# Products of two rows made together for the small q/k tiles, and attention rows that catch up by parts

### What is the reference?

```python
# x: (2, 192, 256, 256) float32, 8 heads
def _L0_conv_ref(x, qkv_w, dw_w, proj_w, temperature):
    qkv = jnp.einsum('oc,bchw->bohw', qkv_w, x)                  # 192 -> 576 channels
    qkv = depthwise 3x3 convolution of qkv with dw_w, 'SAME'
    q, k, v = jnp.split(qkv, 3, axis=1)
    q, k, v = (t.reshape(b, HEADS, c, -1) for t in (q, k, v))    # c = 192 rows of 24 channels x 8 chunks of 32 rows
    q, k = _l2norm(q), _l2norm(k)
    attn = softmax(einsum('bhcn,bhdn->bhcd', q, k) * temperature)
    out = einsum('bhcd,bhdn->bhcn', attn, v).reshape(b, c, h, w)
    return jnp.einsum('oc,bchw->bohw', proj_w, out)

x = x + _L0_conv_ref(_gn(x), ...)                                # _gn: group norm, 32 groups
```

### Which lines change?

In stage 1, ScalarE's two products of q0 and of k_rest were made in every step for the row three ahead. Now the odd steps make them for the row two ahead and for the row three ahead, and the even steps make none of these; k0 keeps its places. GpSimd's queue issues the adding DMAs in the matching order. The evictions of a step's first group (`groups[0]`), which an even step took for the odd step after it, are now taken at the start of every step. In stage 2 a row of attention consists of three parts (main, halves, projection); steps 5, 9 and 13 do one part more than before, so that the last full step has one row and not two.

```diff
-CAUGHT_UP = ROWS2 - 1
+CATCH_UP = (5, 9, 13)
+MAIN, HALVES, PROJECT = range(3)
-def attended_in(r):
-    if r < 2:
-        return []
-    return [r - 2] if r < CAUGHT_UP else [r - 2, r - 1] if r == CAUGHT_UP else [r - 1]
+def parts_done(r):
+    return 0 if r < 2 else 3 * (r - 1) + sum(r >= at for at in CATCH_UP)
+def late_parts(r):
+    return [divmod(n, 3) for n in range(parts_done(r - 1), parts_done(r))]
...
# GpSimd, the adding DMAs
-            for r in range(1, ROWS1):
-                add_products(DVE_TILES, r)
+            for r in range(1, 3):
+                for m in DVE_TILES:
+                    add_product(m, r, 1)
+            for r in range(ROWS1):
+                if r + 2 < ROWS1:
+                    add_product("k0", r + 2, 2)
+                if r % 2 and r + 2 < ROWS1:
+                    add_product("q0", r + 2, 1)
+                    add_product("k_rest", r + 2, 1)
+                if r + 3 < ROWS1:
+                    add_product("k0", r + 3, 1)
+                if r % 2 and r + 3 < ROWS1:
+                    add_product("q0", r + 3, 1)
+                    add_product("k_rest", r + 3, 1)
...
# TensorE, stage 2
-                for i, n in enumerate(attended_in(r)):
-                    attend_main(n)
-                    attend_half(n, 0)
-                    if i == 0:
+                for n, part in late_parts(r):
+                    if part == MAIN:
+                        attend_main(n)
+                    elif part == HALVES:
+                        attend_half(n, 0)
                         first_conv(sum(parts[1:2], []))
-                    attend_half(n, 1)
-                    if i == 0:
+                        attend_half(n, 1)
                         first_conv(sum(parts[2:], []))
-                    project(n)
+                        parts = []
+                    else:
+                        project(n)
...
# ScalarE, take_step
-                if r == 0 or r % 2 == 0:
-                    take_u(groups[0])
+                take_u(groups[0])
                 take_pixels("k0", r, (0, 1))
                 if r + 2 < ROWS1:
                     end_products(DVE_TILES, r + 2)
...
                     square("q0", r)
-                    take_u(after)
                     square("k_rest", r)
                     square("q_rest", r)
-                    if ahead:
-                        begin_products(("q0", "k_rest"), r + 3)
                 else:
                     take_u(groups[3])
                     take_pixels("k_rest", r, (0, 1))
                     square("q0", r)
                     take_u(groups[4])
                     square("k_rest", r)
+                    if r + 2 < ROWS1:
+                        begin_products(("q0", "k_rest"), r + 2)
                     if ahead:
                         product("k0", r + 3, 0)
                         product("k0", r + 3, 1)
                         product("q0", r + 3, 0)
-                        product("q0", r + 3, 1)
+                        product("k_rest", r + 3, 0)
                     if r + 1 < ROWS1:
                         take_row_pair(r + 1)
                     if ahead:
-                        product("k_rest", r + 3, 0)
+                        product("q0", r + 3, 1)
                         product("k_rest", r + 3, 1)
```

More of the change, by code:

```diff
@@ L445, in _ @@
                     pool.memset(logits_mem[0:LQ, HEADS * LK:], 0.0).then_inc(at_zeroed, 1)
-                for n in attended_in(r):
-                    add_out(n)
+                for n, part in late_parts(r):
+                    if part == PROJECT:
+                        add_out(n)
         @block.tensor
@@ L755, in _ @@
                     transpose_attn()
-                for i, n in enumerate(attended_in(r)):
-                    attend_main(n)
-                    attend_half(n, 0)
-                    if i == 0:
+                for n, part in late_parts(r):
+                    if part == MAIN:
+                        attend_main(n)
+                    elif part == HALVES:
+                        attend_half(n, 0)
                         first_conv(sum(parts[1:2], []))
-                    attend_half(n, 1)
-                    if i == 0:
+                        attend_half(n, 1)
                         first_conv(sum(parts[2:], []))
-                    project(n)
-                if not attended_in(r):
+                        parts = []
+                    else:
+                        project(n)
+                if not late_parts(r):
                     first_conv(sum(parts[1:], []))
@@ L909, in _, with take_step @@
             take_u(first_fills1[n + 6:])
-            def take_step(r, fills, after):
+            def take_step(r, fills):
                 groups = fill_groups(r, fills)
                 ahead = r + 3 < ROWS1
-                if r == 0 or r % 2 == 0:
-                    take_u(groups[0])
+                take_u(groups[0])
                 take_pixels("k0", r, (0, 1))
@@ L960, in _ @@
                 if r:
-                    take_step(r - 1, step_fills1[r], fill_groups(r, (step_fills1 + step_fills2[:1])[r + 1])[0])
+                    take_step(r - 1, step_fills1[r])
                 else:
@@ L1003, in exps @@
                 ins.then_inc(exps_ready, 1)
-            take_step(ROWS1 - 1, step_fills2[0], [])
+            take_step(ROWS1 - 1, step_fills2[0])
             act.wait_ge(sums_ready, 1)
@@ L1013, in _ @@
                     take_attn()
-                for i, n in enumerate(attended_in(r)):
-                    if i == 0:
+                for n, part in late_parts(r):
+                    if part == HALVES:
                         take_u(sum(parts[1:2], []))
-                    take_attended(n)
-                    if i == 0:
+                        take_attended(n)
                         take_u(sum(parts[2:], []))
-                    take_out(n)
-                if not attended_in(r):
+                        parts = []
+                    elif part == PROJECT:
+                        take_out(n)
+                if not late_parts(r):
                     take_u(sum(parts[1:], []))
```

### What did one profiled run look like?

One profiled execution on the slowest core, in us unless ns is written; L12 is line 12 of the kernel. 1 busy time (PEld: TensorE's weight loads), 2 busy tenths in 40 slices (PEclk: granted clock), 3 DMA queues, 4 the chain that ended last, 5 costly groups with the idle time before them and its releaser, 6 DMA issues.

```text
span 1696.9 us, 27084 instructions; the slowest of 8 cores (1686.7 to 1696.9 us)
## 1 busy us (share of the span) xinstructions
PE 1347.8 (79%) x11032; PEld 740.9 (44%) x11032; DVE 1518.5 (89%) x1133; ACT 1107.7 (65%) x2351; POOL 148.1 (9%) x175
## 2 busy tenths in 40 slices
PE   0002988988988988988988988989876699999996
PEld 0001324544544544444444444445432466655675
DVE  5787799898999999899899999999959989999991
ACT  0000558788878889888898888888665455655531
POOL 0000000111111011011011101101000011110110
PEclk9999998988988988989989989989899899999999
DMA  9998375576586576666666756756445388777854
GB/s 304 343 343 293 109 182 117 138 193 149 131 200 149 135 189 149 147 177 149 159 166 148 170 145 160 171 132 161 126 130 144 95 193 200 178 173 171 201 96 65
DMA packets 44620, 287.70 MB, mean 170 GB/s; under 512 B 7760, under 2 KB 8912, under 8 KB 25040
## 3 DMA queue, kind: packets, MB, share of 16 engines
q0 software_dynamic: 24336, 132.66, 40.7%
q1 hardware_dynamic: 20160, 153.31, 26.3%
HBM read 147.00 MB, written 25.18 MB: 101 GB/s over the span
## 4 chain that ended last, share of the span: by engine, by line
PE 55%; ACT 15%; DVE 15%; DMA 9%; issue 6%; SPq 1%; ACTq 0%; POOL 0%; POOLq 0%
PE psum L498 18%; PE psum L572 10%; PE psum L503 9%; DVE conv_mem L1148 8%; PE psum L521 7%; DMA u_mem<-x_img 6%; PE psum L563 6%; ACT product_mem L881 5%; ACT junk L851 3%; DVE qk_mem L1057 3%; ACT qk_mem L830 2%; ACT u_mem L807 2%; ACT conv_mem L881 2%; DVE qk_mem L1148 1%; PE psum L680 1%
## 5 line engine op out<-in xcount | busy, mean ns | idle before, releaser
L1148 DVE SCALAR_TENSOR_TENSOR conv_mem<-u_mem,taps,conv_mem 128x1024 f32<-128x1024 f32 (+1 forms) x599 | 947.2, 1656 | 52.0 <-DMA conv_mem<-product_mem 46.7
L498 PE MATMUL psum<-x_ring,w_main 128*128 128x512 f32 (+1 forms) x1104 | 443.3, 648 | 57.8 <-ACT u_mem L807 51.4
L807 ACT ACTIVATE u_mem<-psum,u_bias 128x512 f32<-128x512 f32 x382 | 242.4, 691 | 158.8 <-PE psum L503 155.3
L1148 DVE SCALAR_TENSOR_TENSOR result<-u_mem,taps,result 128x1024 f32<-128x1024 f32 (+1 forms) x146 | 254.1, 1775 | 34.4 <-ACT u_mem L807 17.0
L881 ACT ACTIVATE product_mem<-u_mem,taps 128x2048 f32<-128x2048 f32 (+1 forms) x153 | 240.9, 1574 | 3.8 <-DMA result<-product_mem 3.8
L498 PEld LDWEIGHTS psum<-x_ring,w_main 128*128 128x128 f32 (+1 forms) x1104 | 136.8, 172 | 240.4 <-ACT u_mem L807 116.4
L503 PE MATMUL psum<-x_ring,w_rest 64*128 64x512 f32 (+1 forms) x1104 | 237.1, 639 | 0.0
L421 POOL DMA_DIRECT2D conv_mem<-product_mem x107 | 92.2, 862 | 1106.3 <-ACT product_mem L881 1096.7
L572 PE MATMUL psum<-qk_mem 128*96 128x192 f32 x1024 | 174.1, 328 | 11.1 <-ACT qk_mem L830 11.1
L572 PEld LDWEIGHTS psum<-qk_mem 128*96 128x96 f32 x1024 | 163.8, 163 | 28.4 <-ACT qk_mem L830 14.6
L563 PE MATMUL psum<-ident,conv_mem 128*128 128x128 f32 x832 | 123.0, 295 | 66.6 <-ACT qk_mem L830 66.6
(11 more groups left out here) (122 smaller groups left out, 1136.4 us busy)
## 6 DMA issues: line engine op xcount, KB each, us to landing
conv_mem<-product_mem POOLq DMA_DIRECT2D x53, 1024.0 KB, 7.9
x_ring<-x_k SPq DMA_DIRECT2D x34, 1536.0 KB, 8.3
u_mem<-x_img SPq DMA_DIRECT2D x23, 2048.0 KB, 19.7
conv_mem<-product_mem POOLq DMA_DIRECT2D x54, 512.0 KB, 5.8
x_ring<-x_v SPq DMA_DIRECT2D x18, 1536.0 KB, 8.4
result<-product_mem POOLq DMA_DIRECT2D x20, 1024.0 KB, 7.9
out_dram<-x_own SPq DMA_DIRECT2D x16, 768.0 KB, 8.5
out_dram<-result POOLq DMA_DIRECT2D x16, 768.0 KB, 15.5
```

The source lines that it names most:

```text
L498: pe.matmul(to, w_main[:, col:col + width], x_ring[:, x_set % 2, s:s + 3:2, :], start=True, stop=False)
L807: ins = act.activation(rows, bank, ACT.Identity, bias=u_bias[:, i:i + 1])
L1148: dve.scalar_tensor_tensor(acc, u[m][:, (g + dy) % 4, :, dx:dx + W], taps[:, i, k:k + 1], acc, ALU.mult, ALU.add).then_inc(taps_done[m], 1)
```

### How fast was the old version?

| what | before |
|---|---|
| median of 3 runs | 1715.05 us |
| profiled execution, its own time | 1698.74 us |
| its span, slowest core (all cores 1686.7 to 1696.9) | 1696.9 us |
| busy, share of the span: TensorE / VectorE / ScalarE / GpSimd | 79 / 89 / 65 / 9% |
| mean granted TensorE clock, per core | 0.935 to 0.939 |
| chain that ended last: TensorE / ScalarE / VectorE / DMA / issue | 55 / 15 / 15 / 9 / 6% |

### What was expected?

VectorE's own 59.5 us per two steps was the floor. Stage 1's 50 us and stage 2's 5 us were put together as some 50 us off 1699 to 1715 us, giving 1657 us, range 1630 to 1695 us.

### What happened to the run time?

The kernel now needs 2.7% less time.

| what | before | after |
|---|---|---|
| median of 6 runs each | 1709.52 us | 1672.72 us |
| ratio, after to before | | 0.9731, 95% interval 0.9674 to 0.9789 |
| profiled execution, its own time | 1698.74 us | 1654.01 us |
| spans of the cores | 1686.7 to 1696.9 us | 1632.1 to 1652.2 us |
| mean granted TensorE clock, per core | 0.935 to 0.939 | 0.949 to 0.973 |

Runs in which one die ran at a lower clock are left out of the ratios but not of the medians. The kernel is faster by 2.7%, inside the forecast range. Where the time went is read on core 3, whose span fell from 1696.4 to 1633.7 us, 62.7 us; it is read because its clock was undisturbed in both.

What follows compares the result with a forecast made beforehand.

Steps and rivals of the forecast that it cites:

- The chain in the even step: Stage 1, even step: ScalarE's squares and four 1.04 us products delay TensorE's banks; its 5.55 us stall should shrink to about 1.
- The floor and the pair of steps: Stage 1: VectorE's own work, 59.5 us per two steps, is the floor; two steps go from 64.9 to about 61.5 us.
- The lateness of the odd row: Stage 1: odd row's q0 and k_rest products come 19 to 23 us into the step; the loop comes to 60 to 61.
- 10 us of lateness: Strongest contrary case: added products land 10 us later than reckoned, loop 65 to 66 us; with stage 2 catch-up, 1720 us.
- The clock: TensorE may be granted a little less clock when its gaps close; no separate size given.
- the 50 us of the forecast: Stage 1: 3.4 us saved over each of 15 pairs of steps, 50 us; at the floor it would be 80.
- the catch-up by parts: Stage 2: one row's parts done earlier could give 15 us of VectorE's 24.8 us end wait; counted as 5 us.
- this danger: Stage 2: evictions delayed by the moved parts may delay VectorE; no separate size given.

### Why was the prediction right?

The main cause of the outcome: in the even step ScalarE stood between TensorE and its banks with work that could wait, and the change took that work out, until VectorE's own taps became the limit. Two steps fell from 64.8 to 60.4 us through stage 1; with the stage 1 change alone the kernel took 0.9593 of the time before (0.9566 to 0.9620). The catch-up in stage 2 alone cost time, 1.0069 (1.0038 to 1.0099). The two multiply to 0.966, and the whole change measured 0.9731 (0.9674 to 0.9789); what the rest is was not separated. A lower clock may be a part of it: in the three executions behind that ratio the slowest core had a mean grant of 0.948 to 0.955, and with the stage 1 change alone no core was below 0.963.

**The chain in the even step: right.** The forecast was that squares and four products of 1.04 us stood ahead of the evictions that free TensorE's banks, that TensorE's 5.55 us stall would shrink to about 1 us, and that ScalarE had 4.57 us idle in the odd step for them. Measured: a stall of 0.91 us at that place, and 0.39 us of idle time left. TensorE has not become busy throughout, as it now waits for VectorE instead (42.1 us from 300 to 1150 us on core 3, none before).

**The floor and the pair of steps: right in kind, one term small.** The forecast took VectorE's own work per two steps as 59.5 us, from one pair of steps with 5.4 us of waits. Over 13.3 pairs (300 to 1160 us on core 3) the waits were 56.1 us, 4.2 each, and 64.8 less 4.2 gives a floor of 60.6, and the kernel sits on it: VectorE busy 848.65 of 850 us, the pair 60.4. The forecast of 61.5 us for the pair missed by 1.1.

**The lateness of the odd row: right, and underrated as a risk.** The loop over the odd step, the products, their adding and one row of VectorE was put at 60 to 61 us, just above the floor. With those products made 3.8 us later the pair took 64.8 us and the kernel 1.0018 of the time before (0.9997 to 1.0039). The forecast gave 10 us of lateness as the price of losing the gain; under 4 were enough. It also looked at the loop only, and not at its first turn. The q0 and k_rest products of row 3 are made 13.6 us later than before (the second pair's start on ScalarE, core 3: 274.35 and 287.90 us), and VectorE waited 14.2 us for the first of them; on the eight cores it waited 10.0 to 17.1 us up to 310 us, against 0 to 3.3 before and 0 to 3.0 with the evictions moved alone. An earlier place for these first products was not tried.

**The eviction's new place: missed.** The forecast counted only the products. With the evictions moved alone the pair fell to 63.1 us and the kernel to 0.9834 (0.9734 to 0.9934), because ScalarE had stood 1.95 us in the middle of the even step's squares, waiting for the convolutions that it was to evict (core 3 before):

```profile
725.90 1.27 ACT L807 ACTIVATE u_mem<-psum,u_bias 128x512 f32<-128x512 f32 x2 [1.95 <-PE psum L503]
```

With the evictions moved its waits for such convolutions fell from 54.4 to 28.0 us between 300 and 1150 us, some 2 us a pair. The other 2.7 us, from 63.1 to 60.4, came when the products were moved as well; they were not moved alone. With both, VectorE's floor is reached.

**The clock: wrong direction.** The forecast allowed for a little less clock when TensorE's gaps close. The mean grant rose from 0.92 to 0.97 over 300 to 1150 us on core 3. Before, it was 0.71 over the 6 us of the stall and 0.50, the lower of the two levels (1.2 GHz), over the next 6: a stall costs twice. The windows of core 5 before (the last three figures of a row are the granted clock, the DMA share and GB/s):

```profile
732.00:738.00 6.00, 0.45 (x3) 0.45 (x3) 6.00 (x4) 6.00 (x12) 1.54 (x2) 0.71 0.88 312
738.00:744.00 6.00, 5.02 (x12) 2.30 (x10) 6.00 (x5) 5.58 (x13) 1.04 (x2) 0.50 1.04 197
744.00:750.00 6.00, 6.00 (x27) 3.01 (x27) 5.22 (x5) 4.32 (x13) 0.00 (x0) 0.94 0.52 105
```

With matmuls put into the stall, pairs in which the clock stayed up took 62.8 us and those in which it fell 64.5 us, so up to 2.0 of the 64.8 us were the slow work behind the stall and not the stall. This drop is one that the Trainium skill describes ("TensorE: Matmul & The Clock Gate", What's actually happening: the array's default is the throttled clock, and activity releases it); the trace agrees with it by the 0.50 behind 5.55 us of idle time.

On two cores the allowance did come true. The window of core 4 after, and below it that of core 6:

```profile
380.00:420.00 40.00, 39.06 (x197) 19.74 (x196) 40.00 (x28) 35.16 (x91) 2.58 (x3) 0.81 0.54 129
```

```profile
380.00:420.00 40.00, 36.58 (x219) 20.46 (x220) 40.00 (x27) 38.29 (x89) 4.30 (x5) 1.00 0.66 176
```

Cores 4 and 5 were granted 0.81 from 340 to 460 us, and their third and fourth pairs took 65.4 to 66.4 us, against 57.8 to 63.3 on the other six. Core 4 was the slowest, 1652.2 us, where the median core had 1640; pairs of 65.4 and 67.6 us later in its stage 1 are a part of that. That the closed gaps brought the lower grant is not shown: in an execution of the kernel before that took 1715.03 us, two cores of each die had 0.919 to 0.925, and the longest spans of their die. The same page (Seeing it yourself) states a current limit of 13/16, 81.2%, on a whole die whose cores run dense matmuls; the level agrees, the reach does not, as core 6 of the same die was granted 0.96 to 1.00 in those windows.

**The handover to stage 2: missed.** Before, VectorE waited 4.75 and 12.33 us for ScalarE's evictions in the first row of v, and 1.1 us for its last squares. After, none of these is there; with the evictions moved alone the first two still were (5.1 and 11.6 us), so this gain came with the products. It is one of the reasons why the reduction that closes stage 1 came 67.9 us earlier on core 3 and not the 50 us of the forecast. VectorE's waits for added products up to there fell from 60.8 to 16.1 us, of which 14.7 are the new ones at the start, and the handover gave 18.2; the other 5.0 us are a difference in its busy time between the two marks (989.95 and 984.94 us from 215 us on). So the pairs gave about 59 us where 50 were forecast, and the handover and the start, neither of them in the forecast, nearly cancel.

**Stage 2: the step of the forecast that failed.** It counted 5 us gained from the catch-up by parts. The wait of VectorE for TensorE at the end did shrink, by 7.8 us (8.7 with the catch-up alone), but from ScalarE's first eviction of a projected row to VectorE's last copy it took 342.0 us and not 334.1, and VectorE waited 15.4 us for products of late rows (10.8 us of them ahead of its last). The forecast named this danger, the evictions that the moved parts delay, and then gave it less than it cost: 12 us of the whole by the ratio of 1.0069, with the gain of the tail already in it (on core 3 of the whole change, 13.3 us more in stage 2 and 8.1 less in the tail, 5.2 us).

Part of it looks like a new knot. Step 13 now projects both row 11 and row 12, and GpSimd's queue issues both stores behind the last row's adds. Row 11's result was evicted at 1538.63 us, and its store was issued at 1567.70, in one go with row 12's. ScalarE's eviction of row 13 then waited for the buffer, and TensorE for the bank; the timelines of GpSimd, ScalarE and TensorE, core 3 after:

```profile
1567.70 2.12 POOL L438 DMA_DIRECT2D out_dram<-result  x2
```

```profile
1585.19 1.64 ACT L1013 ACTIVATE result<-psum 128x384 f32<-128x384 f32 x4 [7.97 <-DMA out_dram<-result]
```

```profile
1585.73 7.08 PE L665 MATMUL psum<-conv_mem,u_mem 24*128 24x256 f32 x58 [3.89 <-ACT result L1013]
```

With the catch-up alone ScalarE waited 7.61 us at the same place. That this wait is a part of the loss is read from the trace; an earlier store was not tried, so its share stays open.

The total came near the forecast, 1672.72 against 1657 us, and in part that is luck, as misses of opposite sign met. On core 3 stage 1 gave 17.9 us more than the 50 that were forecast, and stage 2 lost 5.2 us where 5 were to be gained; the lower clock of cores 4 and 5, which the forecast did allow for, took some more.

### What carries over to other kernels?

Look at what stands in an evicting engine's queue ahead of the instruction that frees a bank: work that nobody needs yet, and evictions that arrive too early and make the queue wait, are both on the chain, and both can move to a step where that engine idles. Then work out two new limits at once, the fullest engine's own time and the latest moment at which the moved work is needed; here they were 60.6 us and about the same, and 3.8 us of lateness gave everything back. Look at the first turn of the loop by itself, where nothing stands ready yet: here it cost 10 to 17 us. Work moved forward to shorten a tail must be paid out of slack in the queue of every engine that takes part in it, the stores' queue too; measure such a half by itself, for here it hid behind the good one.

### What did the runs show of the hardware?

- A stall of TensorE of 5.5 us was followed by a grant of 0.50, in which four matmuls of 512 columns took 3.78 us and not 1.9. Behind a gap of only 1.81 us, with 0.22 us of idle time ahead of it, the grant fell in some pairs of steps (2.86 us for the same four) and stayed up in others (1.98 us), with the same instructions.
- Three grants were seen: 1.00, 0.50 and, on two cores for 120 us, 0.81, at which 48 matmuls that take 5.33 us took 6.49.
- Each float32 matmul call on 128 columns left two records in the trace; 84 of them took 9.64 us, 115 ns each.
- On core 3 between 300 and 1150 us the adding DMAs of 512 KB landed 5.3 to 5.5 us after their issue before, and 5.5 to 7.0 after (medians by tile), those of 1 MB 7.6 to 7.8 us, so that half the bytes took well over half the time.
